# Third attention stage: mask as 36 constant contraction rows, transposed maxima in another PSUM bank, preparation spread over four steps

**Profiler page.** One profiled execution on the slowest core, in us unless ns is written; L12 is line 12 of the kernel. 1 busy time (PEld: TensorE's weight loads), 2 busy tenths in 40 slices (PEclk: granted clock), 3 DMA queues, 4 the chain that ended last, 5 costly groups with the idle time before them and its releaser, 6 DMA issues. The chain is left out here.

```text
span 1056.5 us, 29936 instructions
## 1 busy us (share of the span) xinstructions
PE 843.4 (80%) x12165; PEld 541.1 (51%) x12165; DVE 586.2 (55%) x1514; ACT 478.8 (45%) x813; POOL 447.5 (42%) x652
## 2 busy tenths in 40 slices
PE   3599999999999999977879888999448608878730
PEld 2266566656666665534545555655226405656530
DVE  3366666666666665613655455564478607766510
ACT  3256566655555554422444333544237408757400
POOL 5333333333333332117333455322167750677775
PEclk9699999999999999997999898999569958989865
DMA  6765555546534334043212221210201322543332
GB/s 187 167 153 117 115 122 126 132 101 163 136 108 117 108 106 123 12 91 90 55 39 62 61 61 28 63 37 2 60 30 48 120 96 81 116 74 42 33 33 25
DMA packets 69033, 90.80 MB, mean 86 GB/s; under 512 B 8968, under 2 KB 60232, under 8 KB 65352
## 3 DMA queue, kind: packets, MB, share of 16 engines
q1 hardware_dynamic: 55624, 78.03, 29.0%
q0 software_dynamic: 12128, 8.86, 6.0%
q10 hardware_dynamic: 1152, 2.10, 0.7%
HBM read 44.24 MB, written 44.52 MB: 84 GB/s over the span
## 5 line engine op out<-in xcount | busy, mean ns | idle before, releaser
L966 ACT ACTIVATE PR<-BP 128x1024 f32<-128x1024 f32 x192 | 197.2, 1027 | 164.7 <-PE BP L668 164.7
L1237 DVE TENSOR_REDUCE negmax<-BP 128x8 f16<-128x1024 f32 x192 | 234.7, 1224 | 61.1 <-PE BP L651 59.2
L677 PE MATMUL BO<-PR,Vc 128*32 128x128 f32 x3072 | 127.4, 285 | 16.6 <-POOL Vc L1527 16.3
L677 PEld LDWEIGHTS BO<-PR,Vc 128*32 128x32 f32 x3072 | 74.1, 111 | 38.1 <-POOL Vc L1527 17.2
L1446 POOL TENSOR_SCALAR ve<-mv 128x4 f32<-128x4 f32 x24 | 5.6, 232 | 207.8 <-DVE mv L1144 207.8
L975 ACT COPY OTs<-BO 128x256 f32<-128x256 f32 x96 | 35.7, 372 | 121.1 <-PE BO L677 120.7
L1562 POOL DMA_INDIRECT out<-KA,orow x40 | 64.8, 1621 | 58.1 <-issue 52.8
L1525 POOL COPY Vc<-arena 128x108 f32<-128x108 f32 x96 | 27.0, 281 | 132.4 <-PE BO L677 97.5
L1553 POOL DMA_INDIRECT XE<-Z,sidx x64 | 71.0, 1109 | 19.8 <-issue 18.9
L651 PE MATMUL BP<-KA,QA 64*128 64x128 f16 (+1 forms) x1536 | 78.6, 224 | 0.0
L663 PE MATMUL BP<-QA,KA 64*128 64x128 f16 (+1 forms) x1536 | 76.6, 219 | 1.8 <-issue 1.8
(11 more groups left out here) (324 smaller groups left out, 2110.7 us busy)
## 6 DMA issues: line engine op xcount, KB each, us to landing
QA<-qstack_a SPq DMA_DIRECT2D x16, 384.0 KB
KA<-kstack_a SPq DMA_DIRECT2D x16, 384.0 KB
XE<-hid SPq DMA_DIRECT2D x8, 650.0 KB, 6.0
arena<-XE SPq DMA_DIRECT2D x7, 650.0 KB, 5.0
KA<-in_w SPq DMA_DIRECT2D x14, 256.0 KB, 4.7
QA<-qstack_b SPq DMA_DIRECT2D x16, 192.0 KB
KA<-kstack_b SPq DMA_DIRECT2D x16, 192.0 KB
QA<-qstack_c SPq DMA_DIRECT2D x16, 192.0 KB
```

The lines of the kernel that those rows point to most:

```text
L677: last = pe.matmul(pvT[32 * hh:32 * hh + 32, (g // GS) * P:(g // GS + 1) * P], Vc[tile.par][:, h, :], PR[:, h, :], start=(g % GS == 0), st ...
L966: nc.scalar.activation(PR[:, SL * u:SL * u + SL, :].rearrange("p h n -> p (h n)"), BP[u][:], ACT.Exp).then_inc(t["e"], 1)
L1237: nc.vector.tensor_reduce(negmax[:, :, SL * u:SL * u + HG], BP[u][:].rearrange("p (i h n) -> p i h n", i=2, h=HG), AX.X, ALU.max, negate=T ...
```

**Starting point.**

- median of 3 runs: 1067.49 us (1064.77 to 1073.55)
- the profiled execution: time, span: 1058.31 us, 1056.5 us
- busy share of the span: TensorE, VectorE, ScalarE, GpSimd: 80%, 55%, 45%, 42%
- mask products: 256 for each of two sources in each of three stages, mean of one: 400 to 413 ns
- 100 to 420 us (stages a and b): TensorE busy, granted clock: 315.5 of 320 us, 1.00
- 570 to 650 us (stage c): TensorE busy, granted clock: 71.2 of 80 us, 0.94
- 570 to 650 us: VectorE, ScalarE, GpSimd busy: 46.8, 34.7, 34.7 us
- a step's first half of value products, 16 of them, around 610 us: 0.64 us
- four normalising passes of 128x128: on VectorE, on GpSimd: 1.17 us, 3.15 to 3.25 us
- first and last transposition of maxima in stage c: 503.0, 730.4 us

**Task.**

```python
def block(x, ctx, mask):                                # 4096 tokens a core: 32 tiles of 128 tokens, width 128
    x = x + attn(layernorm(x))                          # stage a: causal, 16 heads of 8, plus a tanh term
    x = x + cross_attn(layernorm(x), ctx, mask)         # stage b: softmax(where(mask, q k / sqrt(8), -1e9)) v
    x = x + ffn(layernorm(x))
    return x

def ffn(hidden):                                        # stage c and the experts behind it
    ln1 = layernorm(hidden) * ln1_weight + ln1_bias
    scores = einsum('sbhd,tbhd->bhst', q, k) / sqrt(8)
    attn = softmax(where(causal, scores, -1e9))
    hidden_after_attn = hidden_states + attn_out @ proj_weight.T
    x = layernorm(hidden_after_attn) * ln2_weight + ln2_bias
    # router, top 2 of 8 experts with a capacity, gelu, weighted sum added to hidden_after_attn
```

**Modification.** Stage c no longer writes its mask with products. The causal mask is made of rows of the contraction: 4 rows for the blocks and 32 for the places within a block, constant, in float16 and scaled by 32768. They are built once, expanded in device memory, and copied into rows 24 to 59 of each half of both query and key buffers before stage c uses them; these rows held zeros. The first score product of a group now opens the bank's accumulation itself. In all three stages the transposed maxima go to the bank of the value products (`BO`), no longer to `BK[3]`, and the second half of the scores by key is issued before the wait for their copy. In stage c the slices of preparation for VectorE and GpSimd stand at other steps, and `normalise_tokens` goes from GpSimd to VectorE, which gets a second slot for `fill` at the end of a step.

```diff
@@ -179,6 +181,7 @@
         ident16 = sb("ident16", [P, P], F16)
         identb = sb("identb", [P, P], BF16)
         half = sb("half", [P, C])
+        steps = sb("steps", [P, 3, P], F16)
         WT = {n: sb("w_" + n, [D, D]) for n in
               ("aq", "ak", "av", "ao", "bq", "bk", "bv", "bo", "cq", "ck", "cv", "co")}
         jbd = sb("jbd", [D, D])
...
@@ -283,7 +286,7 @@
 
         pvT = BO[:, 0:2 * P]
         pvO, oT, yO = BW[:, 0:2 * P], BW[:, 2 * P:3 * P], BW[:, 3 * P:4 * P]
-        mT = BK[3][:, 0:P // 2].bitcast(F16)
+        mT = BO[:, 2 * P:2 * P + P // 2].bitcast(F16)
         lgB = PJ0[:, 0:C * E]
         xrT = full["tq"]
 
@@ -294,6 +297,8 @@
         XD = scratch("XD", [T, P, D])
         ZB = scratch("ZB", [HALF - 3 * HD, SL * C * P // 2])
         XE = scratch("XE", [NSLOT + 2 * NTOK, ROW])
+        steps_q, steps_k = (scratch("steps_" + n, [NHID, P], F16) for n in "qk")
+        wide_q, wide_k = (scratch("wide_" + n, [NHID, SL * C, P], F16) for n in "qk")
 
 
 
...
@@ -398,9 +404,36 @@
                                      src[c, HD * i:HD * i + HD].rearrange("d p s n -> (d p) (s n)")
                                      ).then_inc(loaded[b], 16)
 
+            def narrow_steps():
+
+                sp.wait_ge(s_steps, 3)
+                for dst, blocks, within in ((steps_k, 0, 0), (steps_q, 1, 2)):
+                    sp.dma_start(dst[0:4], steps[31:P:32, blocks]).then_inc(s_narrow, 16)
+                    for b in range(4):
+                        sp.dma_start(dst[4:NHID, 32 * b:32 * b + 32], steps[0:32, within, 0:32]).then_inc(s_narrow, 16)
+
+            def widen_steps():
+                sp.wait_ge(s_narrow, 160)
+                for dst, src in ((wide_q, steps_q), (wide_k, steps_k)):
+                    sp.dma_start(dst, bc(src, 1, [NHID, SL * C, P])).then_inc(s_wide, 16)
+
+            def load_steps(b):
+
+                sp.wait_ge(s_wide, 32)
+                wait_apart(sp, SC.t["s_t"], 2 * C * (SC.chunks + b - 1))
+                for dst, src in ((QA[b], wide_q), (KA[b], wide_k)):
+                    for i in range(2):
+                        at = HALF * i + SC.rows
+                        sp.dma_start(dst[at:at + NHID].rearrange("r s n -> r (s n)"),
+                                     src.rearrange("r t n -> r (t n)")).then_inc(padded[b], 16)
+
             def work(k, j, w):
                 if j:
                     return
+                if w.s and w.s.name == "a" and k == 3 and w.c == 3:
+                    narrow_steps()
+                if w.s and w.s.name == "a" and k == 3 and w.c == 5:
+                    widen_steps()
                 if w.s and k == 0:
                     store(w.s, w.c, [("q", "q"), ("k", "k")])
                 if w.s and k == 1 and w.s.tanh:
@@ -413,6 +446,8 @@
                     sp.wait_ge(SB.t["x"], SB.before + C * w.rc + C)
                     sp.dma_start(XD[bass.ts(w.rc, C)].rearrange("t p d -> p t d"), X[:, bass.ts(w.rc, C), :]
                                  ).then_inc(s_xd, 16)
+                    if w.rc == NC - 2:
+                        load_steps(0)
 
             def attend(front, mid, tail, fill):
                 fill(0)
...
@@ -642,26 +678,29 @@
 
             def scores_by_query(tile, u):
 
-                c = tile.k
+                c, own_mask = tile.k, tile.s.name == "c"
                 at, rows = slice(c * P, (c + 1) * P), tile.s.depth
-                masks(tile.s, u, 0)
+                if not own_mask:
+                    masks(tile.s, u, 0)
                 for hh in range(HG):
                     for i in range(2):
                         own = slice(HALF * i, HALF * i + rows)
                         last = pe.matmul(BK[2 * u + i][:, hh * P:(hh + 1) * P], QA[tile.buf][own, HG * u + hh, at],
-                                         KA[tile.buf][own, HG * u + hh, at], start=False, stop=(hh == HG - 1))
+                                         KA[tile.buf][own, HG * u + hh, at], start=own_mask and hh == 0,
+                                         stop=(hh == HG - 1))
                 last.then_inc(tile.s.t["s_m"], 1)
 
             def scores_by_key(tile, u):
 
-                c = tile.k
+                c, own_mask = tile.k, tile.s.name == "c"
                 at, rows = slice(c * P, (c + 1) * P), tile.s.depth
-                masks(tile.s, u, 1)
+                if not own_mask:
+                    masks(tile.s, u, 1)
                 for hh in range(HG):
                     for i in range(2):
                         own = slice(HALF * i, HALF * i + rows)
                         pe.matmul(BK[2 * u + i][:, hh * P:(hh + 1) * P], KA[tile.buf][own, HG * u + hh, at],
-                                  QA[tile.buf][own, HG * u + hh, at], start=False, stop=False)
+                                  QA[tile.buf][own, HG * u + hh, at], start=own_mask and hh == 0, stop=False)
                 for hh in range(HG):
                     for i in range(2):
                         own = slice(HALF * i, HALF * i + HALF)
@@ -683,8 +722,8 @@
                 if front:
                     if front.k == 0:
                         pe.wait_ge(loaded[front.buf], 64 * front.loads)
-                        if front.s.name == "b" and front.chunk < 2:
-                            pe.wait_ge(padded[front.buf], 64)
+                        if front.s.name != "a" and front.chunk < 2:
+                            pe.wait_ge(padded[front.buf], 64 if front.s.name == "b" else 128)
                     wait(pe, t["e"], 2 * front.n - 3)
                     if mid and not tail:
                         pe.wait_ge(t["mx"], 2 * mid.n + 1)
@@ -694,7 +733,7 @@
                 if front:
                     wait(pe, t["e"], 2 * front.n - 2)
                     if mid and not tail:
-                        pe.wait_ge(t["sh"], mid.n + 1)
+                        pe.wait_ge(t["mx"], 2 * mid.n + 2)
                     scores_by_query(front, 1)
                 fill(0)
                 if tail:
@@ -711,18 +750,20 @@
                 fill(1)
                 if front:
                     pe.wait_ge(t["mx"], 2 * front.n + 2)
+                    wait(pe, t["sh"], front.n)
                     pe.transpose(mT, negmax[:].rearrange("p i c -> p (i c)")[:, 0:P], ident16[:]).then_inc(t["mtr"], 1)
+                if mid:
+                    scores_by_key(mid, 1)
                 fill(2)
                 if tail:
                     pe.wait_ge(t["o"], tail.n + 1)
                     wait(pe, t["ot"], tail.n)
                     pe.transpose(oT, O[:].rearrange("p h d -> p (h d)"), ident[:]).then_inc(t["otr"], 1)
                 if mid:
+                    pe.wait_ge(t["v"], mid.n + 1)
+                    wait(pe, t["oc"], mid.n)
                     if front:
                         pe.wait_ge(t["sh"], front.n + 1)
-                    scores_by_key(mid, 1)
-                    pe.wait_ge(t["v"], mid.n + 1)
-                    wait(pe, t["oc"], mid.n)
                     values(mid, 0)
                 if tail:
                     pe.wait_ge(t["ot"], tail.n + 1)
@@ -731,12 +772,11 @@
             prologue(SA, work)
             pe.wait_ge(s_later, 16 * N_LATER)
             transpose_mask(1)
-            transpose_mask(2)
-            pe.wait_ge(s_setup, 4)
+            pe.wait_ge(s_setup, 3)
             pe.matmul(BO[:, 0:P], ones[:], visdiag[:], start=True, stop=True).then_inc(s_vis, 1)
             pe.wait_ge(s_swap, 32)
             stage_loop(SA, None, SB, attend, work)
-            pe.wait_ge(s_swap, 96)
+            pe.wait_ge(s_swap, 64)
             stage_loop(SB, SA, None, attend, work)
             stay_warm(44)
             prologue(SC, work_warm)
@@ -1125,11 +1165,13 @@
                 dve.wait_ge(s_m01, 2)
                 nc.vector.tensor_scalar(MASK["b"], visdiag[:], visible[:], NEG, ALU.subtract,
                                         ALU.mult).then_inc(s_setup, 1)
-                nc.vector.tensor_copy(MASK["c"], maskf[:, 1, :]).then_inc(s_setup, 1)
                 dve.wait_ge(s_setup, 2)
                 nc.vector.tensor_scalar(visdiag[:], ident[:], visible[:], None, ALU.mult).then_inc(s_setup, 1)
                 copy_mask(1)
-                copy_mask(2)
+                nc.vector.tensor_scalar(steps[:, 0], maskf[:, 1, :], STEP / NEG, None, ALU.mult).then_inc(s_steps, 1)
+                nc.vector.tensor_scalar(steps[:, 2], ident16[:], STEP, None, ALU.mult).then_inc(s_steps, 1)
+                dve.wait_ge(s_steps, 2)
+                nc.vector.tensor_scalar(steps[:, 1], steps[:, 0], STEP, None, ALU.add).then_inc(s_steps, 1)
                 dve.wait_ge(s_vis, 1)
                 nc.vector.tensor_copy(visrow[:], BO[:, 0:P]).then_inc(s_vis, 1)
 
@@ -1213,18 +1255,26 @@
                 dve.wait_ge(R["lg"], c + 1)
                 nc.vector.tensor_copy(LG[:, bass.ts(c, C), :].rearrange("p t e -> p (t e)"), lgB).then_inc(R["lgc"], 1)
 
+            def normalise_tokens(c):
```

(63 more changed lines are left out.)

**Predicted.** TensorE was taken to pace all three stages before, and VectorE to limit the third after the change. 1067.5 - 65 (gross gain) + 10 (given back) gave 1012 us, range 998 to 1036.

**Effect.** Run time went down by 3.2%.

The kernel after takes 1034.58 us (median; 1031.89 to 1037.03), the kernel before 1068.42 us (1064.77 to 1073.55). The ratio is 0.9677, 95% interval 0.9636 to 0.9717: 34 us faster. The prediction said 1012 us.

A forecast was written before the change was run, and what follows sets the result against it.

The forecast's parts named there:

- The stall on GpSimd: Third stage: nearly all of TensorE's 16 us wait for GpSimd's value copy goes, plus about 5 us of clock dips.
- The mask products: Third stage: removing four sets of 0.34 us in each of 32 tiles takes 44 us from TensorE's stream.
- VectorE's chain: Third stage: VectorE limits at 5.1 to 5.4 us a tile, 22 to 23 a chunk, giving back some 10 us.
- Moving the maxima to another bank: Stages one and two: they stay bound by TensorE, so moving the transposed maxima gains 0 to 3 us.
- The strongest way to the other side: Third stage: gaps lower TensorE's clock, its 5.2 us a tile near 9, kernel about 1085 us; chance of slower 0.03.
- The work behind the third stage: After the third stage's loop: this work moves up with the stage; no size given.

**Why the prediction was right in direction and too hopeful in size.**

**Main cause of the outcome.** The kernel is 34 us faster (1068.42 to 1034.58 us) because stage c, the third attention stage, got 44.4 us shorter (227.6 to 183.2 us from its first to its last tile) while a part of the same change, the earlier place of the second half of the scores by key, slowed the first two stages. Built up in steps, the medians are: moving the maxima and issuing the second half of the scores by key earlier, +14.1 us (1067.76 to 1081.88); spreading the preparation, -24.6 us (to 1057.24); the mask as constant rows, -22.7 us (to 1034.58). Each step is uncertain by 5 to 7 us. The two profiled executions differ by only 21.7 us, since that of the kernel before was 10 us under its median.

**The stall on GpSimd: right.** The prediction gave 16 us for TensorE's wait for the value copy that GpSimd made behind a long run of preparation, and 5 us for the clock lost after it. Measured 24.6 us for both together, no different within the noise; they were not measured apart, and the spreading also moved slices of VectorE's work. The wait is gone from the trace, and in the same stretch of work the granted clock of TensorE is 1.00, where it was 0.95 of 2.4 GHz; a chunk of four tiles fell from 32.4 to 28.5 us. That clock loss follows idleness in this trace: the granted clock was 1.00 from 645 to 650 us, then TensorE waited 3.19 us for the copy, and from 653.6 to 658 us it was 0.50, the lower level of 1.2 GHz. The 16 value products right behind the wait took 1.08 us where 0.64 is usual.

**The mask products: mechanism right, size off.** The prediction took 0.34 us for each of four sets in 32 tiles, 44 us, and had VectorE's chain give back about 10 us, with 22 to 23 us for a chunk. Measured is a net gain of 22.7 us and usual chunks of 24.7 us, so about 21 us were given back. The step that failed is the averaging over the four steps of a chunk: it compared VectorE's chain with TensorE's work for a mean tile. On that footing a usual chunk gives next to nothing back: with the preparation spread and the masks still products it took 28.48 us; less 5.44 us of mask products that makes 23.0, no more than the 22 to 23 us of VectorE's chain. It took 24.7. (The five terms of VectorE's chain, put at 5.1 to 5.4 us a tile, add up to 5.0.)

The steps are unequal. Each lost 4 x 0.34 = 1.36 us of TensorE work. In the kernel with masks by products the four steps of a usual chunk take 7.86, 7.21, 6.33 and 7.08 us, in the kernel after 6.37, 6.76, 5.08 and 6.51. Two gained about all of it (1.49 and 1.25 us), the other two only 0.45 and 0.57. In the second of the four, VectorE measures four finished tiles ahead of the maxima (609.07 us), and these start only at 610.34 though their scores began at 608.57; in the fourth, a copy of 128x512 values (621.22) stands ahead of them. With half the elements in each maxima pass (0.68 us instead of 1.22) those same two steps became 0.75 and 0.68 us shorter, while the other two became 0.29 and 0.08 us longer. So VectorE's chain sets the pace in two steps of four, where nearly all of the 1.7 us lies that a usual chunk gave back, and slack in the other two does not help. The second to sixth chunk account for some 9 us of the give-back. The rest lies in the first chunk and from the seventh on, which together became only 5.2 us shorter. Half the elements shortened stage c by 10.9 us in all, 5.5 us of it in these outer chunks; what else holds them was not isolated. TensorE's waits for ScalarE's copy of the value products did not move with the maxima (7.4 and 7.6 us from 545 to 700 us). Whether half the elements would also shorten a stage that still has its mask products was not run.

**Moving the maxima to another bank, and the earlier scores that came with it: wrong in sign.** The prediction gave 0 to 3 us of gain, because TensorE was 99% busy in the first two stages and so had little idle time to win. It looked only at what the edit freed (a wait for VectorE's copy) and not at what the moved products had been hiding. Masks, scores and shifts of the second key half, some 0.9 us of TensorE work (93.89 to 94.79 us in the kernel after with the old order), had stood between the transposition of a tile's output and the output product, which needs ScalarE's copy of it. With them moved ahead, only about 0.6 us of value products is left there, and in the step that the timelines show ScalarE's copy comes behind two 0.7 us preparation passes in its queue, in either order. From the turning of the output to its product it is 1.67 us in both kernels; with the new order TensorE stands still for 0.83 us of it. The output product's weight loads waited 11.5 us for that copy from 50 to 250 us, where they had waited 1.2, and 200 us are some seven chunks that each lost 1.5 us. A usual chunk of the first stage went from 25.95 to 27.45 us, of the second from 25.07 to 25.99. With the old order put back and the new bank kept the kernel took 1020.18 us, 14.4 us less, and a usual chunk of the first stage 25.96 us, so the bank itself neither cost nor gained anything there; with the new bank and order alone, on the kernel before, 1081.88 us, 14.1 us more than before.

The Trainium skill, page "PSUM — Partial Sum Buffer", section "Engine vs sequencer instructions", says that ScalarE's queue is strictly first in, first out, and that TensorE's products start and complete in program order. The trace of the kernel after agrees: the copy started at 100.78 us right behind the passes ahead of it, though its input had been turned by about 99.7, and TensorE's next product waited for it until 101.09.

The new order is not bad everywhere. The seventh chunk of the second stage took 22.45 us with it and 24.06 without, that of the third stage 21.47 and 24.04, and the third stage as a whole 183.2 and 187.3. These chunks have little preparation to fill in; that TensorE is not the limit there, so that issuing the keys early can help, is the likely reason, but it was not tested. Nor was a kernel run that has the new order in the third stage alone.

**The strongest way to the other side** was a lower TensorE clock throughout the third stage for want of work. It did not come: from 570 to 650 us the granted clock was 1.00, though TensorE was busy for 72.0 of 80 us. The work behind the third stage moved up with it, as the prediction said: 325.7 us from the last copy of maxima to the end before, 322.0 after.

**The sum.** 1067.5 - 65 + 10 gave 1012 us. With the measured terms it is 1067.8 + 14.1 - 24.6 - 22.7 = 1034.6 us. The order of the keys accounts for 14 us of the miss and the mask's give-back for 11 us; the stall came out 4 us above what was taken, which is within the noise.

**What to carry to other kernels.**

When an instruction is moved ahead in a busy engine's queue, ask what round trip through another engine it was covering, not only which wait it escapes: here some 0.9 us of products covered ScalarE's copy, and moving them cost 0.9 to 1.5 us in each chunk of four tiles in the first two stages. When work is taken from the limiting engine of a pipelined loop, compare the chains step by step and not as a mean; with unequal steps about half of the 44 us that the mask products took was given back. And when a stage's work stays the same but an edit touches its shared loop, read the length of its usual chunk in both traces: a large gain in one stage hid a loss of 14 us in the other two.

**What the runs showed of the hardware beyond what was expected.**

In the first two stages TensorE sometimes stands still for 1.0 to 2.5 us in the middle of a set of products with nothing that it waited for ("issue"). One such place in the kernel after (timeline), and the stretch around it (start:end, length, busy us and count of TensorE, its weight loads, VectorE, ScalarE and GpSimd, granted clock, DMA share, GB/s):

```profile
120.10 0.58 PE L676 MATMUL BP<-swaps_a,identb 64*64 64x512 bf16 x1 [2.35 <-issue]
120.62 0.61 PE L702 MATMUL BP<-QA,KA 48*128 48x128 f16 x8
```

```profile
118.00:124.00 6.00, 3.90 (x38) 2.45 (x39) 1.37 (x8) 2.10 (x3) 0.00 (x0) 0.66 0.03 3
```

The granted clock of those 6 us is 0.66, a mix of its two levels, 1.2 and 2.4 GHz: it was 1.00 from 108 to 117.7 us, and 0.50 from 120.1 to 125 us, after TensorE had been idle for 2.35 us. Eight score products are listed at 0.61 us there, where 0.40 is usual. That chunk took 33.05 us where 27.45 is usual. Such places lie elsewhere in every kernel, also in those without constant rows. Stage a of the profiled execution of before had two (at 111.70, 1.78 us, and at 219.53, 1.00 us), that of the kernel after four, 6.6 us in all. That goes some way to explain why stage a was only 204.0 us before. What the engine stands still for was not found.

The same normalising pass over four 128x128 tiles takes 3.13 us on GpSimd and 1.11 us on VectorE (four operations listed at 340 ns each that overlap, in the kernel after), and a reduction over every other element of a row in PSUM took 0.68 us for 512 elements against 1.22 for 1024.
